# The last steps of a four-layer graph network: order of TensorE's work at the end, two scale operations on VectorE, and the last store on another queue

## What was changed

The score products of the last pair (items 46 and 47) are issued directly behind that pair's second features, chunk by chunk, item 46 into bank 0 and item 47 into bank 3 (cleared in step 8); ScalarE copies these features in two parts. Then come item 46's linear value, the first chunk of item 47's (now in the bank of the transposed inputs), the transposes of the weights, the other two chunks, and the contexts. In the second relational layer the sum and the reciprocal of the norm's scale move from GpSimd to VectorE (`pair_scale`), for all pairs but the last. VectorE's tail has another order. The last item's store is issued by ScalarE. The diff leaves out the declarations of a constant and of three semaphores.

```diff
--- before.py
+++ after.py
@@ -387,6 +391,10 @@
 
             early = LAST - 3 <= n <= LAST - 2
             return whole_inputs[:, n % 4].rearrange("p c i -> p (c i)") if early else z[:, n % 2]
+
+        def lin_bank(n):
+
+            return T_BANK if n == LAST else LIN_BANK
 
         def context_bank(n):
             return bank[:, PAIR_CTX[n % 2], 0:D]
@@ -538,10 +546,10 @@
                 if s % 2 == 0 and item(2) is not None:
                     for n in (item(2), item(2) + 1):
                         load_edges(n)
-                ended = (LAST - 1, LAST) if s == RUN + LAG[REL] - 1 else (item(7), item(6)) if s % 2 else ()
+                ended = (LAST - 1,) if s == RUN + LAG[REL] - 1 else (item(7), item(6)) if s % 2 else ()
                 for n in ended:
                     if n is not None and n // PAIRS == ALL[-1]:
-                        sp.wait_ge(*((last_ready, 1) if n == LAST else fin_ready.upto(n)))
+                        sp.wait_ge(*fin_ready.upto(n))
                         sp.dma_start(out_t[n % PAIRS], normed[:, n % PAIRS]).then_inc(stored, 16)
                 prefetch(2, s)
 
@@ -737,6 +745,10 @@
                         pe.wait_ge(*m_out[1].upto(first - 1))
                     else:
                         pe.wait_ge(*qk_kept[0].upto(first - 1))
+                if (first, m) == (LAST - 1, 1):
+                    for c in range(C):
+                        feature_major(QK_AT, first, m, (c,)).then_inc(last_features, 1)
+                    return
                 last = feature_major(QK_AT, first, m, chunks)
                 if C - 1 in chunks:
                     last.then_inc(m_ready[m].sem, 2)
@@ -852,23 +864,29 @@
             def relational_steps():
                 def products(first):
 
-                    pe.wait_ge(*m_out[1].upto(first + 1))
+                    if first != LAST - 1:
+                        pe.wait_ge(*m_out[1].upto(first + 1))
                     if masked_u_ready.has(first - 1):
                         pe.wait_ge(*masked_u_ready.upto(first - 1))
                     else:
                         pe.wait_ge(u_clean, 1)
                     pe.wait_ge(*xt_plain_ready.upto(first + 1))
                     us = first // 2 % 2
-                    for j in range(2):
-                        at = U_AT + j * P
-                        for c in range(C):
-                            for part, cols in enumerate((slice(0, N + N // 2), slice(N // 2, 2 * N))):
-                                for g in range(2):
-                                    rows = slice(g * N + part * N // 2, g * N + (part + 1) * N // 2)
-                                    both = m_kept[:, us, c, j, g].rearrange("p m n -> p (m n)")
-                                    last = nc.tensor.matmul(bank[rows, PAIR_BANK, at + cols.start:at + cols.stop],
-                                                            whole(first + j)[:, c, rows], both[:, cols],
-                                                            start=(c == 0), stop=(c == C - 1))
+                    by_item = [(j, c) for j in range(2) for c in range(C)]
+                    by_chunk = [(j, c) for c in range(C) for j in range(2)]
+                    for j, c in by_chunk if first == LAST - 1 else by_item:
+                        bk, at = (LAST_BANKS.step * j, U_AT) if first == LAST - 1 else (PAIR_BANK, U_AT + j * P)
+                        if first == LAST - 1 and j == 1 and c == 0:
+                            pe.wait_ge(last_u_clean, 1)
+                        if first == LAST - 1 and j == 0:
+                            pe.wait_ge(last_features_kept, c + 1)
+                        for part, cols in enumerate((slice(0, N + N // 2), slice(N // 2, 2 * N))):
+                            for g in range(2):
+                                rows = slice(g * N + part * N // 2, g * N + (part + 1) * N // 2)
+                                both = m_kept[:, us, c, j, g].rearrange("p m n -> p (m n)")
+                                last = nc.tensor.matmul(bank[rows, bk, at + cols.start:at + cols.stop],
+                                                        whole(first + j)[:, c, rows], both[:, cols],
+                                                        start=(c == 0), stop=(c == C - 1))
                     last.then_inc(u_ready.sem, 2)
 
                 def transpose_deltas(first):
@@ -902,9 +920,33 @@
                         weights_split(n // PAIRS, 2)
                     value(n, 0, LIN_BANK)
 
+                def last_lin(chunks):
+
+                    x = LAST % 4
+                    for c in chunks:
+                        for k, (l, r) in enumerate(((xt_hi, w_hi), (xt_hi, w_lo), (xt_lo, w_hi))):
+                            last = nc.tensor.matmul(bank[:, lin_bank(LAST), 0:D], l[:, x, c], r[:, 4 * (ALL[-1] % 2) + 2, c],
+                                                    start=(c == 0 and k == 0), stop=(c == C - 1 and k == 2))
+                    if C - 1 in chunks:
+                        last.then_inc(value_ready[0].sem, 1)
+
+                def end():
+
+                    products(LAST - 1)
+                    lin(LAST - 1)
+                    last_lin((0,))
+                    transpose_deltas(LAST - 1)
+                    last_lin((1, 2))
+                    contexts(LAST - 1)
+
                 def body(s, item):
                     first, ended = item(4), s % 2 == 0 and item(4) is not None
                     m, batch = batch_at(s, item)
+                    if s >= RUN + 1:
+                        if s == RUN + 1:
+                            features(batch, m)
+                            end()
+                        return
                     if ended:
                         products(first)
                     if s % 2 == 0 and item(3) is not None:
@@ -1151,6 +1193,16 @@
                         done = nc.scalar.activation(delta_t[keys], both[keys, of], ACT.Copy)
                     done.then_inc(delta_parts_ready.sem, 2)
 
+                def keep_last_features():
+                    act.wait_ge(*u_ready.upto(LAST - 4))
+                    for first, end in ((0, 2), (2, 3)):
+                        act.wait_ge(last_features, end)
+                        at = slice(QK_AT + first * 2 * P, QK_AT + end * 2 * P)
+                        kept = m_kept[:, (LAST - 1) // 2 % 2, first:end, :, :, 1]
+                        nc.scalar.activation(kept.rearrange("p c j g n -> p (c j g) n"),
+                                             flat_bank[:, at].rearrange("p (x n) -> p x n", n=N), ACT.Copy
+                                             ).then_inc(last_features_kept, end - first)
+
                 def keep_features(first, m):
                     act.wait_ge(*m_ready[m].upto(first + 1))
                     if u_ready.has(first - 3):
@@ -1214,7 +1266,9 @@
                                          ).then_inc(fin_ready.sem, 1)
 
                 def end():
+                    keep_last_features()
                     pair_exponentials(LAST - 1)
+                    keep_lin(LAST - 1)
                     take_deltas(LAST - 1)
                     load_roots()
                     last_context_statistics()
@@ -1223,10 +1277,12 @@
                     late_z_statistics()
                     root_of_last_z()
                     finish_late()
+                    act.wait_ge(last_ready, 1)
+                    nc.scalar.dma_start(out_t[LAST % PAIRS], normed[:, LAST % PAIRS]).then_inc(stored, 16)
 
                 def body(s, item):
-                    if s >= RUN + 2:
-                        if s == RUN + 2:
+                    if s >= RUN + 1:
+                        if s == RUN + 1:
                             end()
                         return
                     m, batch = batch_at(s, item)
@@ -1370,6 +1426,14 @@
                 dve.wait_ge(before_last_sum, 1)
                 nc.vector.reciprocal(ln[:, n % 2, 6:7], ln[:, n % 2, 2:3]).then_inc(before_last_scale, 1)
                 dve.wait_ge(before_last_scale, 1)
+
+            def pair_scale(first):
+                dve.wait_ge(*ln_root.upto(first + 1))
+                dve.wait_ge(*denom_ready.upto(first + 1))
+                nc.vector.scalar_tensor_tensor(out=ln[:, :, 2], in0=ln[:, :, 1], scalar=(float(D) / (D - 1)) ** 0.5,
+                                               in1=denom[:, :, 0], op0=ALU.mult, op1=ALU.add).then_inc(ln_sum.sem, 2)
+                dve.wait_ge(*ln_sum.upto(first + 1))
+                nc.vector.reciprocal(ln[:, :, 6], ln[:, :, 2]).then_inc(ln_scale.sem, 2)
 
             def scale_and_offset(n):
                 dve.wait_ge(*centred.upto(n))
@@ -1550,15 +1614,21 @@
                 dve.wait_ge(*heads_ready.upto(2 * RUN - 2))
                 nc.vector.memset(bank[:, PAIR_BANK, U_AT:U_AT + 2 * P], 0.0).then_inc(u_clean, 1)
 
+            def clear_last_products():
+
+                dve.wait_ge(*heads_ready.upto(2 * RUN - 1))
```

(29 more changed lines are left out.)

## The computation

```python
temper = sqrt(384)
adj_tri = triu(adj, k=1)
diag_mask = triu(adj, k=0) - adj_tri
for l in range(2):
    m_left  = einsum('bsh,oh->bso', h, W_left[l])
    m_right = einsum('bsh,oh->bso', h, W_right[l])
    u_left  = einsum('bih,bjh->bij', h, m_left) / temper
    u_right = einsum('bih,bjh->bij', h, m_right) / temper
    u = u_left * adj_tri + u_left * diag_mask + u_right * swapaxes(adj_tri, 1, 2)
    delta = exp(u) * adj
    attention = delta / (sum(delta, axis=2, keepdims=True) + 1e-10)
    h_lin = einsum('bsh,oh->bso', h, W_lin[l]) + b_lin[l]
    ctx = matmul(attention, h_lin)
    sigma = std(ctx, axis=-1, ddof=1)
    h = relu((ctx - mean(ctx)) / (sigma + 1e-3) * ln_a[l] + ln_b[l])
out = layernorm(x + h)          # eps 1e-5
```

## Baseline

| | |
|---|---|
| median of 3 runs | 364.04 us |
| the profiled execution's own time | 363.49 us |
| its span on the slowest core | 361.8 us |
| granted TensorE clock over the span | 0.991 |
| TensorE busy | 346.7 us, 96% |
| VectorE busy | 265.0 us, 73% |
| ScalarE busy | 215.3 us, 60% |
| GpSimd busy | 188.1 us, 52% |
| share of TensorE in the chain that ended last | 83% |
| last contexts' products start | 351.14 us |
| last operation (VectorE, normalised output) ends | 359.04 us |

### One profiled run, no edit

How to read it: one execution, slowest core, us unless ns; L and a number is a source line. 1 busy time by engine, 2 the same in 40 slices (tenths; PEclk the granted TensorE clock), 3 DMA queues, 4 the chain that set the end, 5 groups by cost and what they waited for, 6 DMA issues and landing times.

```text
span 361.8 us, 10402 instructions; the slowest of 8 cores (360.5 to 361.8 us)
## 1 busy us (share of the span) xinstructions
PE 346.7 (96%) x3820; PEld 314.4 (87%) x3820; DVE 265.0 (73%) x687; ACT 215.3 (60%) x462; POOL 188.1 (52%) x349
## 2 busy tenths in 40 slices
PE   8999999999999999999999999999999999999970
PEld 5888799898999899999999999999988989898860
DVE  2559788998997879888877777466655775477876
ACT  4555667666573464655466757684665465536356
POOL 6046636547667354444445668757734443335440
PEclk9999999999999999999999999999999999999996
DMA  7584523301202113113131211343023000001012
GB/s 187 155 212 146 115 71 97 112 4 53 70 9 69 30 28 93 29 51 93 29 93 28 74 49 29 97 113 98 10 80 82 15 3 16 15 4 58 19 43 87
DMA packets 21122, 24.10 MB, mean 67 GB/s; under 512 B 11344, under 2 KB 18000, under 8 KB 21072
## 3 DMA queue, kind: packets, MB, share of 16 engines
q1 hardware_dynamic: 21072, 23.44, 24.0%
HBM read 18.62 MB, written 1.57 MB: 56 GB/s over the span
## 4 chain that ended last, share of the span: by engine, by line
PE 83%; issue 7%; DVE 5%; ACT 2%; POOL 2%; DVEq 0%; POOLq 0%; ACTq 0%
PE bank L561 58%; PE bank L595 5%; PE bank L792 3%; PE bank L776 3%; PE bank L749 3%; PE bank L635 3%; PE bank L661 2%; PE bank L869 2%; PE bank L647 2%; PE bank L896 1%; DVE y_b L1384 1%; PE bank L673 1%; PE bank L808 1%; DVE stats L1332 1%; POOL attn_work L1879 1%
## 5 line engine op out<-in xcount | busy, mean ns | idle before, releaser
L561 PE MATMUL bank<-w_hi,xt_hi 128*128 128x384 f32 x234 | 84.0, 359 | 0.1
L561 PE MATMUL bank<-xt_hi,w_hi 128*128 128x256 f32 x288 | 83.2, 289 | 0.5 <-ACT m_kept L1158 0.5
L561 PE MATMUL bank<-xt_lo,w_hi 128*128 128x256 f32 x288 | 80.2, 278 | 0.0
L561 PE MATMUL bank<-xt_hi,w_lo 128*128 128x256 f32 x288 | 80.2, 278 | 0.0
L561 PE MATMUL bank<-w_hi,xt_lo 128*128 128x384 f32 x234 | 78.7, 336 | 0.0
L561 PE MATMUL bank<-w_lo,xt_hi 128*128 128x384 f32 x234 | 78.6, 336 | 0.0
L561 PEld LDWEIGHTS bank<-xt_hi,w_hi 128*128 128x128 f32 x288 | 54.1, 188 | 4.7 <-issue 4.4
L1879 POOL TENSOR_TENSOR attn_work<-attn_work,vec 128x384 f32<-128x384 f32 x32 | 33.1, 1056 | 42.2 <-ACT attn_work L1003 42.2
L561 PEld LDWEIGHTS bank<-xt_lo,w_hi 128*128 128x128 f32 x288 | 54.4, 189 | 0.0
L561 PEld LDWEIGHTS bank<-xt_hi,w_lo 128*128 128x128 f32 x288 | 54.2, 188 | 0.0
L561 PEld LDWEIGHTS bank<-w_hi,xt_hi 128*128 128x128 f32 x234 | 44.0, 188 | 3.9 <-issue 1.5
(11 more groups left out here) (180 smaller groups left out, 728.4 us busy)
## 6 DMA issues: line engine op xcount, KB each, us to landing
w_raw<-in_weights SPq DMA_DIRECT2D x18, 576.0 KB, 4.6
v_in<-v_kept_tile SPq DMA_DIRECT2D x64, 49.5 KB, 2.0
vec<-in_vectors SPq DMA_DIRECT2D x6, 288.0 KB, 4.6
normed<-in_x SPq DMA_DIRECT2D x8, 192.0 KB, 4.6
edges<-in_adj SPq DMA_DIRECT2D x48, 32.0 KB, 1.8
out<-normed SPq DMA_DIRECT2D x8, 192.0 KB, 1.9
vec<-in_vectors SPq DMA_DIRECT2D x2, 480.0 KB, 6.5
vec<-in_vectors SPq DMA_DIRECT2D x4, 192.0 KB, 3.7
```

What stands on the lines that cost most here:

```text
L561: last = nc.tensor.matmul(outp, l(c), r(c), start=(c == 0 and k == 0), stop=(c == C - 1 and k == 2))
```

## On the chip

The edit hardly moved the run time (+0.27%).

The changed kernel takes 365.14 us against 364.04 us before, each the median of 9 runs; the ratio is 1.0027, 95% interval 1.0017 to 1.0038. It is slower by about 1.1 us. Medians are over all runs, while the ratios leave out those in which cores of one die had a lower granted clock (here one of the nine after, 403.81 us, with a clock of 0.84 to 0.91 on that die). In the profiled executions the cores' spans are 361.9 to 363.5 us after and 360.5 to 361.8 us before.

A forecast was written before the change was run, and what follows sets the result against it. The prediction took a nearly always busy TensorE, hand-overs through VectorE and, at the end, VectorE's own chain as the bound. 0.76 us lost, 0.25 and 0.25 gained made 0.26 us more: 364.3 us, range 363.2 to 365.1.

The forecast's parts named there:

- within 0.2%: Whole kernel: the case that its time stays within 0.2% of that before the change; chance 0.50.
- the case that had been given 0.23: Whole kernel: the case that the change makes it slower by over 0.2%; chance 0.23.
- 0.38 us per pair: VectorE, two steps before the end: two scale operations of about 0.15 us each, with hand-overs; 0.76 us lost for two pairs.
- The way to the other side: Additions absorbed while the residual waits for GpSimd, contexts gain the full 0.7 us; with the store 0.95 us less, 363.1 us.
- The gain in the tail: Last pair's contexts, at 351.14 before, start 0.1 to 0.7 us sooner through earlier score products; taken as 0.25 us.
- The forecast for TensorE: Tail: last pair's score products end near 346.3, about 1.4 us sooner; the last linear value product starts about 349.5.
- the residual that would meet GpSimd's addition: VectorE's tail, ahead of the linear values' copy: probably meets GpSimd's bias addition; such a residual took 1.38 us beside one of 1.20.
- The store's 0.25 us: Kernel's end: the last store, issued at 359.3 before, starts about 0.25 us sooner from ScalarE, a gain of 0.25 us.
- 0.76 less 0.5: Whole kernel: 0.76 us lost by scale operations, 0.25 gained at the contexts and 0.25 by the store; 0.26 us more.

## Looking back

### Why the prediction was right and wrong

Forecast was 364.3 us, 0.26 us more than before, in a range of 363.2 to 365.1, with "within 0.2%" as the likeliest case (0.50); measured was 365.14 us, 1.1 us more, ratio 1.0027. The direction was right, and so was the main cause, but the time stands at the upper end of the range and in the case that had been given 0.23, because every term was too kind to the change.

**The main cause: two small operations on VectorE, ahead of work that TensorE waits for.** The sum and the reciprocal of the norm's scale were put behind the low-part subtraction of steps 13 and 15, and the logits of the next pair follow a residual later. The interval from subtraction to logits grew from 3.72 to 4.22 us and from 3.71 to 4.19 us. With this move alone the kernel took 364.58 us against 363.64, ratio 1.0020. With everything but this move it took 363.74 against 363.64, ratio 1.0002, the same.

**The term that was mis-sized: 0.38 us per pair.** The prediction took it from two operations on a single column at the end, and so 0.76 us for two pairs. It is 0.50 and 0.48 us, together 0.98. The operations on two columns start 0.25 us apart and the next follows 0.28 us later, not 0.18 and 0.20. The rows show besides why none of it was absorbed. VectorE's two-input operation that starts beside GpSimd's bias addition of 1.2 us is held, and ends 0.4 us behind it. Before, the residual was the operation held (1.38 us for 0.55). After, it is the one ahead of it, the second of the two that apply scale and offset, `y_b` (1.92 us for both in place of 1.14), and the residual still has to run, for 0.54 us. No run took the bias addition away, so this second part is read off the rows.

**The way to the other side failed at that hold.** It was said that the two additional operations might be absorbed in the time in which the residual waits for GpSimd. They would be if all that stands ahead of the residual still started before GpSimd's addition; one operation no longer did. With the two operations put in VectorE's idle time ahead of the subtraction, both intervals were 3.71 us again.

**A term that was not there at all: 0.35 us of idle time inside the logits of step 16.** After the change VectorE's second logits operation starts 0.87 us behind the first, for 0.52 before, on all eight cores and in every kernel whose VectorE stream ahead of it has the change's full length. Removing one operation and its waits from that stream (the clearing of a bank, put behind it) took it away, and together with the scale operations' better place the kernel took 363.99 us against 363.83, ratio 1.0002. The rows shown of before have no such idle time at the logits, and a prediction from them could have had it only as a risk.

**The gain in the tail, taken as 0.25 us out of 0.1 to 0.7, is nil.** The forecast for TensorE held: with the 1.4 us by which everything is late taken off, the last pair's score products end at 346.3 and its last linear product starts at 349.5, as was said. The copy of the linear values by VectorE was forecast for 350.4 to 351.0, and runs from 350.5 to 351.0. The step that failed comes behind it. The gain of 0.1 to 0.7 was the distance from these times to the old start of the contexts at 351.14; but the contexts start 0.25 us behind the copy's end, a hand-over that was put at nothing, and so 0.1 us later than before. The prediction named the residual that would meet GpSimd's addition ahead of that copy, but gave it only a part of the gain; it took 1.21 us for 0.55, and all of it. With the copy ahead of that residual the last operation started 0.55 us sooner than after the change: from the statistics of step 17 to it 16.52 us, for 17.06 before, so the gain that was forecast could be had.

In the change as it is, this stretch takes 17.10 us. With the scale back on GpSimd it took 17.25, with the scale moved alone 16.88. So the new order by itself cost 0.19 us there, and the shorter way of the scale gave 0.18 us back; the prediction had neither, and these two are all that cancelled.

**The store's 0.25 us does not show.** The prediction took an earlier issue for an earlier end. ScalarE's store was issued sooner behind the last operation, 0.51 us behind its start against 0.77, but on four cores the spans end as far behind that operation as before (3.22 to 3.50 us after, 3.19 to 3.54 before, 3.19 to 3.41 with the store put back on SyncE). It took 2.3 to 2.5 us from issue to landing on these cores, where the medians of SyncE's last stores were 2.0 to 2.4 before and 1.9 to 2.1 with the store put back. The times can't tell 0.25 us here: with the store put back the kernel took 365.29 us against 363.64, ratio 1.0039 (1.0025 to 1.0052), for 1.0027 (1.0017 to 1.0038). On this the Trainium skill (DMA: Bandwidth & Descriptors, "Issuing engines are not separate DMA queues") says that issuing on several engines saves only the sequencer's time to start a transfer; here that time was saved and no time came of it in the rows.

In the sum, on the trace: 0.50 + 0.48 + 0.35 + 0.05 us in the tail is 1.38 us from step 13 to the last operation, and the 1.1 us of the timed runs (0.6 to 1.4 by the interval) agrees. Forecast had been 0.76 less 0.5.

### What to carry to other kernels

Before a small operation is moved to another engine, look at what follows it there: two operations of 0.16 us per pair, placed behind an idle gap of 1.46 us, delayed what followed by 1.0 us in two steps; placed inside the gap they delayed it by nothing. Work brought forward is a gain only as far as the last gate: follow the products, the copy, the hand-over behind the copy and the operation queued ahead of it, and ask which of them will meet a long operation of GpSimd. Judge a change at the end by intervals from one event ahead of it; from core to core they agreed within 0.07 us before and after, and within 0.18 us in the variants, where the spans of the cores differed by over 1 us.

### What the runs showed of the hardware that was not expected

- An operation of VectorE with two inputs from SBUF that starts while GpSimd's addition runs is held: beside an addition of 1.01 us in the tail the residual took 1.21 us for 0.55. One that had started before the addition was not (the first `y_b` operation of step 15, 0.62 us), nor was one with an input from PSUM: before the change a logits operation that lay wholly beside an addition (347.75 to 348.77) took 0.43 us, its usual 0.42, and with the copy of the linear values (one input from PSUM) put first, that copy began beside the addition and took its usual 0.56 us. The Trainium skill (SBUF — State Buffer, "Who interferes with whom") says that a VectorE instruction with two SBUF inputs contends with a GpSimd instruction that reads SBUF; the rows agree. The rows show besides that which operation is held can change while the end of the held one stays 0.4 us behind GpSimd's.
- VectorE stood idle for 0.44 us between two operations that follow each other, at the same instruction on all eight cores, in four kernels with different timing ahead of it. It was absent in the kernel before and in three variants, where the stream ahead was shorter by one to five operations; in one of them the only difference that can have mattered is one operation less ahead of it. It hangs on the place in the stream. The Trainium skill (Runtime: NRT & Kernel Launch, "Instruction fetch mechanics") says that instructions are brought in in blocks of 16 KiB and that crossing from one to the next is mostly hidden; by that page this could be a crossing that isn't. The traces record the packets of two instruction queues, one with 16 KiB in each, the other (q14) with 8 KiB, and the second moves with the length of the stream. Counted from the first logits operation of step 16, its next packet starts 3.3 to 3.6 us later before the change and 3.2 to 3.3 us later with the scale back on GpSimd (one operation more than before), 1.5 to 1.8 us later in the two variants with four more, which have no such idle time, and 1.5 to 1.8 us later in the four kernels with five more, which have it; so on all eight cores of each. That speaks for a fetch at this place, and doesn't prove it: no record says which engine that queue serves, and no run shows that the fetch makes VectorE wait.
